# The first tile of taps takes the common path through HBM, half of x goes to ScalarE, and the opening is reordered

### What does this kernel compute?

```python
Cc = Bc * x * (exp(dtA) - 1) / A             # x (16, 128, 64, 2) read as complex
K  = 2 * einsum('chn,hnl->chl', Cc, exp(dtA[:, :, None] * ell)).real    # (16, 128, 1024)
h  = concatenate([K, txt], axis=1)           # (16, 160, 1024)
h  = h + layernorm(h) @ (attn_weight * block_mask).T
y  = layernorm(h)
h  = h + y @ ffn_kernel + bias + lora(gate, lora_A, lora_B)(y) + lora_shared(y)
```

### What does the change do?

The first block of taps (q = 0) is no longer a special case: its tile is stored, loaded and transposed like the others. For this its products come behind chunk 1 of tile 3 and not chunk 2, the transposes of tile 4 behind chunk 6 and not chunk 4, and the load follows the store at once in the queue. `ltmp` of block 0 moves from VectorE to GpSimd. ScalarE copies the four groups of c_im, with a semaphore of its own. On VectorE, `lo_tile1(4)` comes behind the turns of group 1 and `factors(2)`. The opening has another order on all queues but GpSimd's.

```diff
-        DIRECT = (0,)
+        DIRECT = ()
... sync: the loads, and the first tile of taps
+            sp.dma_start(b_nat[:, :, :], B).then_inc(b_in, 16)
             load_m(2)
+            nat1(1)
             load_m(3)
-            nat1(1)
+            load_m(4)
             load_w(2)
             load_w(3)
-            load_m(4)
+            load_w(4)
             load_m(5)
-            load_w(4)
             load_w(5)
             load_m(6)
             load_m(7)
-            sp.dma_start(b_nat[:, :, :], B).then_inc(b_in, 16)
...
                 for q in TAPS.get(g - 1, ()):
-                    taps_tile(q)
+                    if q:
+                        taps_tile(q)
...
                     store_taps(q)
+                    if q == 0:
+                        taps_tile(q)
... GpSimd
                 if q:
                     pool.wait_ge(l_ok, q)
+                else:
+                    pool.wait_ge(ci_ev, 4)
...
-                if q:
-                    other_factors(q)
+                other_factors(q)
... ScalarE
+            def c_im_out(g):
+                act.wait_ge(c_ok, g + 5)
+                S.activation(c_im[:, :, 4 * g:4 * g + 4], side[g % 2][:, :].rearrange("p (c h) -> p h c", c=4), ACT.Copy)\
+                 .then_inc(ci_ev, 1)
...
+            mean(0)
             hi_tile1(0)
             center(0)
             center(1)
             hi_weight(0)
+            mean(1)
+            hi_weight(1)
             act.wait_ge(turn1_ok, 1)
...
-            hi_weight(1)
-            mean(0)
             hi_tile1(1)
             center(2)
-            spread(0)
-            center(3)
             modes_out(0, 4, 0)
...
-            waves(0, ("decay",))
+            waves(0, ("decay", "low"))
             modes_out(4, 2, 1)
-            waves(0, ("low", "mid"))
+            waves(0, ("mid",))
             hi_tile1(2)
+            c_im_out(0)
+            c_im_out(1)
             waves(0, ("high",))
+            c_im_out(2)
+            c_im_out(3)
...
+                if g == 3:
+                    for q in TAPS[g][1:]:
+                        taps_out(q)
                 if g + 1 < T1:
                     hi_tile1(g + 1)
...
-                for q in TAPS.get(g, ())[1:]:
-                    taps_out(q)
+                if g != 3:
+                    for q in TAPS.get(g, ())[1:]:
+                        taps_out(q)
... VectorE
                 if m:
                     dve.wait_ge(ltmp_ok, QB * m)
+                else:
+                    dve.wait_ge(c_ok, 8)
...
-                if tile is not None:
-                    lo_tile1(tile)
                 V.tensor_tensor(left[q % 2][:, :, :, :], ...).then_inc(lmul_ok, 1)
-
-                if q == 0:
-                    V.tensor_tensor(ltmp[:, :, :, :], ...).then_inc(ltmp_ok, 1)
+                if tile is not None:
+                    lo_tile1(tile)
...
-            lo_weight(6)
             turns(0)
+            lo_weight(6)
+            newton(0)
             lo_weight(7)
-            newton(0)
             c_out(0)
...
-            c_out(4)
-            c_out(5)
             lo_tile1(2)
             add_rows1(1)
-            c_out(6)
-            c_out(7)
...
                     build(1)
                     raw_turns(TURNS[g])
+                    turns(TURNS[g])
+                    factors(2)
                     lo_tile1(4)
-                    turns(TURNS[g])
-                    build(2)
+                    sums(2)
... TensorE
-                if g >= 2:
+                if 2 <= g < 6:
                     pe.wait_ge(c_ev, g - 1)
+                if g >= 6:
+                    pe.wait_ge(ci_ev, g - 5)
...
-            quarter(0, 0, first)
-            block_sums(4)
+            quarter(0, 0, range(6))
             pe.wait_ge(m03_ok, 1)
             mode_transposes(0, 4)
+            block_sums(4)
             weight_tile(2)
-            quarter(0, 0, second)
+            quarter(1, 0, first)
+            quarter(0, 0, range(6, KC))
...
-            quarter(0, 3, range(2))
+            quarter(0, 3, range(6))
             pe.wait_ge(m45_ok, 1)
             mode_transposes(4, 2)
-            quarter(0, 3, range(2, KC // 2))
             c_transposes(0)
-            quarter(0, 3, second).then_inc(gemm_ok, 1)
+            quarter(0, 3, range(6, KC)).then_inc(gemm_ok, 1)
             c_transposes(1)
             c_transposes(2)
+            quarter(1, 3, first)
+            c_transposes(3)
+            c_transposes(4)
             tile_transposes(2)
-            c_transposes(3)
-            quarter(1, 3, first)
-            c_transposes(4)
             c_transposes(5)
             quarter(1, 3, second).then_inc(gemm_ok, 1)
...
-                        if k == {3: 2, EARLY: 5}.get(g, 3):
+                        if k == {3: 1, EARLY: 5}.get(g, 3):
                             for q in TAPS.get(g, ())[0:1]:
                                 tap_products(q)
-                        if k == 4:
+                        if k == (KC - 2 if g == 3 else 4):
                             tile_transposes(g + 1)
```

More of the change, by code:

```diff
@@ L227, in build_fusion_layer @@
         k_ok, k_ev = sem("k_ok"), sem("k_ev")
-        c_ok, c_ev = sem("c_ok"), sem("c_ev")
+        c_ok, c_ev, ci_ev = sem("c_ok"), sem("c_ev"), sem("ci_ev")
         k_out = [sem(f"k_out{i}") for i in range(2)]
@@ L799, in _ @@
             S.activation(par[:, 3, 0:N], par[:, 4, 0:N], ACT.Sin, scale=TWO_PI / 2).then_inc(sin1_ok, 1)
-            hi_weight(1)
-            mean(0)
             hi_tile1(1)
             center(2)
-            spread(0)
-            center(3)
             modes_out(0, 4, 0)
             hi_weight(2)
+            center(3)
+            center(4)
             hi_weight(3)
-            center(4)
-            mean(1)
+            spread(0)
+            spread(1)
             hi_weight(4)
             center(5)
-            spread(1)
             center(6)
             hi_weight(5)
-            hi_weight(6)
             center(7)
@@ L819, in _ @@
             root(1)
+            hi_weight(6)
             hi_weight(7)
-            waves(0, ("decay",))
+            waves(0, ("decay", "low"))
             modes_out(4, 2, 1)
-            waves(0, ("low", "mid"))
+            waves(0, ("mid",))
             hi_tile1(2)
+            c_im_out(0)
+            c_im_out(1)
             waves(0, ("high",))
+            c_im_out(2)
+            c_im_out(3)
             def shared_hi():
@@ L1041, in c_out @@
                 dve.wait_ge(c_ok, g + 1)
-                dst = (c_re, c_im)[g // 4]
-                V.tensor_copy(dst[:, :, 4 * (g % 4):4 * (g % 4) + 4],
+                V.tensor_copy(c_re[:, :, 4 * g:4 * g + 4],
                               side[g % 2][:, :].rearrange("p (c h) -> p h c", c=4)).then_inc(c_ev, 1)
@@ L1126, in factors @@
                  .then_inc(lmul_ok, 1)
-                if q == 0:
-                    V.tensor_tensor(ltmp[:, :, :, :],
-                                    c_im[:, HS * q:HS * (q + 1), :].unsqueeze(3).to_broadcast([P, HS, CH, NA]),
-                                    lead[:, 1, hs, :].unsqueeze(2).to_broadcast([P, HS, CH, NA]), ALU.mult).then_inc(ltmp_ok, 1)
+                if tile is not None:
+                    lo_tile1(tile)
             def sums(q):
@@ L1151, in _ @@
             mask_sums(2)
+            lo_weight(0)
             mask_sums(3)
-            lo_weight(0)
+            lo_weight(1)
             mask_weight(2)
-            lo_weight(1)
             mask_sums(4)
+            lo_tile1(1)
             mask_weight(3)
-            mask_sums(5)
-            lo_tile1(1)
             mask_weight(4)
             lo_weight(2)
+            mask_sums(5)
+            lo_weight(3)
             mask_sums(6)
-            lo_weight(3)
             mask_weight(5)
@@ L1166, in _ @@
             mask_weight(6)
-            dve.wait_ge(den_ok, 1)
-            V.reciprocal(A(14), A(14)).then_inc(recip_ok, 1)
             lo_weight(4)
@@ L1171, in _ @@
             lo_weight(5)
+            dve.wait_ge(den_ok, 1)
+            V.reciprocal(A(14), A(14)).then_inc(recip_ok, 1)
+            turns(0)
             lo_weight(6)
-            turns(0)
+            newton(0)
             lo_weight(7)
-            newton(0)
             c_out(0)
@@ L1482, in _ @@
             weight_tile(0)
+            weight_tile(1)
             block_sums(2)
-            weight_tile(1)
             tile_transposes(1)
             block_sums(3)
-            quarter(0, 0, first)
-            block_sums(4)
+            quarter(0, 0, range(6))
             pe.wait_ge(m03_ok, 1)
             mode_transposes(0, 4)
+            block_sums(4)
             weight_tile(2)
-            quarter(0, 0, second)
+            quarter(1, 0, first)
+            quarter(0, 0, range(6, KC))
+            weight_tile(3)
+            weight_tile(4)
             block_sums(5)
-            weight_tile(3)
-            quarter(1, 0)
+            quarter(1, 0, second)
+            quarter(1, 1, first)
```

(23 more changed lines are left out.)

### What did one profiled run look like?

How to read it: one execution, slowest core, us unless ns; L and a number is a source line. 1 busy time by engine, 2 the same in 40 slices (tenths; PEclk the granted TensorE clock), 3 DMA queues, 4 the chain that set the end, 5 groups by cost and what they waited for, 6 DMA issues and landing times.

```text
span 565.8 us, 8485 instructions
## 1 busy us (share of the span) xinstructions
PE 553.0 (98%) x3286; PEld 490.8 (87%) x3286; DVE 387.8 (69%) x611; ACT 292.1 (52%) x500; POOL 81.3 (14%) x139
## 2 busy tenths in 40 slices
PE   3999999999999999999999999999999999999998
PEld 2999888888888888888978899999999999999997
DVE  7996999999769999654479855555555445555322
ACT  3987367549435943455487943544543344544110
POOL 5884121121111122240100000000000000000000
PEclk9999999999999999999999999999999999999999
DMA  8941044332433348687565786656434554332301
GB/s 308 379 142 64 11 152 138 120 113 80 145 110 112 112 149 286 201 263 237 206 185 140 205 179 160 166 153 188 119 111 122 136 153 149 113 111 80 107 38 75
DMA packets 52359, 85.17 MB, mean 151 GB/s; under 512 B 5198, under 2 KB 38350, under 8 KB 52064
## 3 DMA queue, kind: packets, MB, share of 16 engines
q1 hardware_dynamic: 51984, 80.44, 46.5%
q0 software_dynamic: 336, 4.19, 2.2%
HBM read 42.67 MB, written 31.47 MB: 131 GB/s over the span
## 4 chain that ended last, share of the span: by engine, by line
PE 83%; DVE 8%; POOL 6%; issue 2%; DMA 0%; SPq 0%; ACT 0%; POOLq 0%; DVEq 0%
PE acc L1433 20%; PE acc L1435 20%; PE acc L1434 20%; PE side L1458 4%; PE tp L1433 3%; PE tp L1435 3%; PE tp L1434 3%; PE tp L1410 2%; POOL par L531 1%; PE side L1555 1%; PE side L1542 1%; POOL par L532 1%; PE acc L1656 1%; DVE right L1114 1%; DVE rtmp L1114 1%
## 5 line engine op out<-in xcount | busy, mean ns | idle before, releaser
L1433 PE MATMUL acc<-w_hi,d_hi 128*128 128x512 f32 (+3 forms) x672 | 247.5, 368 | 0.3 <-DVE d_lo L1009 0.2
L1435 PE MATMUL acc<-w_hi,d_lo 128*128 128x512 f32 (+3 forms) x672 | 241.2, 359 | 0.0
L1434 PE MATMUL acc<-w_lo,d_hi 128*128 128x512 f32 (+3 forms) x672 | 240.6, 358 | 0.0
L1435 PEld LDWEIGHTS acc<-w_hi,d_lo 128*128 128x128 f32 x672 | 126.3, 188 | 18.7
L1433 PEld LDWEIGHTS acc<-w_hi,d_hi 128*128 128x128 f32 x672 | 126.6, 188 | 11.5 <-DVE d_lo L1009 1.2
L1434 PEld LDWEIGHTS acc<-w_lo,d_hi 128*128 128x128 f32 x672 | 126.7, 188 | 10.2
L619 POOL TENSOR_TENSOR ltmp<-c_im,lead 128x1024 f32<-128x1024 f32 x15 | 31.5, 2101 | 147.0 <-DVE left L1138 106.9
L1032 DVE STREAM_TRANSPOSE dT<-q_t 128x1024 f32<-128x1024 f32 x20 | 46.0, 2298 | 9.7 <-DMA q_t<-d_t 9.2
L784 ACT ACTIVATE kst<-side 128x512 f32<-128x512 f32 x32 | 18.9, 598 | 55.4 <-PE side L1458 55.3
L1433 PE MATMUL tp<-w_hi,d_hi 128*128 128x256 f32 x160 | 45.0, 281 | 0.0
L1435 PE MATMUL tp<-w_hi,d_lo 128*128 128x256 f32 x160 | 45.0, 281 | 0.0
(11 more groups left out here) (197 smaller groups left out, 808.7 us busy)
## 6 DMA issues: line engine op xcount, KB each, us to landing
q_t<-d_t SPq DMA_DIRECT2D x80, 128.0 KB, 3.5
out_dram<-h_t SPq DMA_DIRECT2D x19, 512.0 KB, 3.8
taps<-kst SPq DMA_DIRECT2D x16, 512.0 KB, 4.1
h_t<-taps SPq DMA_DIRECT2D x16, 512.0 KB, 3.3
mid_x<-h_t SPq DMA_DIRECT2D x16, 512.0 KB, 3.9
h_t<-mid_x SPq DMA_DIRECT2D x16, 512.0 KB, 4.6
m_nat<-in_L_attn_mask_dram SPq DMA_DIRECT2D x8, 512.0 KB, 7.4
w_nat<-in_L_attn_weight_dram SPq DMA_DIRECT2D x8, 512.0 KB, 6.4
```

Source lines behind the costliest of these rows:

```text
L1433: mm(dst, l_hi, r_hi, start=start, stop=False)
L1434: mm(dst, l_hi, r_lo, start=False, stop=False)
L1435: return mm(dst, l_lo, r_hi, start=False, stop=stop)
```

### How fast was the old version?

| | |
|---|---|
| median of 3 runs | 567.84 us (567.53 to 568.99) |
| profiled execution: its own time, its span | 567.63 us, 565.8 us |
| TensorE matmul busy | 553.0 us (98%) |
| VectorE, ScalarE, GpSimd busy | 387.8, 292.1, 81.3 us |
| granted TensorE clock | 0.999 |
| TensorE's idle time in the first 20 us | 9.45 us |
| TensorE's idle time from 20 to 200 us | 0.39 us |

### Faster or slower?

New time over old: 1.0125, so slower.

The changed kernel took 575.11 us (median of 4 runs, 574.75 to 575.93) where the kernel before took 568.22 us beside it: a ratio of 1.0125, 95% interval 1.0113 to 1.0137, or 6.9 us slower. The forecast was 569.1 us with a range of 567.2 to 571.3 us.

The account below looks back on a forecast made before the run. TensorE was taken as the full engine, tile 4's start as set by VectorE's queue: 54.5 + 28.85 = 83.35 us, plus 13.75 us puts tile 5 at 97.1 us, 1.3 us later; 569.1 us forecast, between 567.2 and 571.3 us.

Parts of the forecast that it names:

- Where it acts, and what decides: At tile 4: VectorE's queue up to d_lo sets its start, HBM trip done before, TensorE carries the delay on.
- The opening: Ahead of the tables: VectorE's first table multiply was put at 54.5 us, an estimate, where it was 55.97 us.
- The sum of VectorE's queue: From the tables' start through tile 4's d_lo: 28.85 us in all, where it was 24.8 us.
- The arrival of TensorE: Ahead of tile 4: TensorE could be there at about 79.5 us and waits some 4 us for d_lo.
- The length of tile 4: From tile 4's start to tile 5's: 13.75 us, so tile 5 starts at 97.1 us.
- the 1.3 us forecast: At tile 5: start at 97.1 us against 95.84 us, 1.3 us later, carried by TensorE to the end.

Follow-up runs that it names:

- the kernel with 14: The changed kernel with GpSimd's ltmp of block 2 started only once VectorE has written left of block 2: 574.65 us, 1.0102 of the kernel before.

### Why was the prediction wrong?

The change sends the first tile of taps through HBM, and puts its low part, `lo_tile1(4)`, behind the turns and the first half of the next block's build in VectorE's queue. The kernel became 6.9 us slower (575.11 against 568.22 us, ratio 1.0125; 8.3 us between the profiled executions). The main cause is that place in VectorE's queue: with that order alone put back the changed kernel took 569.25 us, 1.0026 of the kernel before, 5.6 us less. In the changed kernel TensorE waited 5.65 us for that low part, then ran its next 12 matmuls at half clock, and carried the delay to the end.

- **Where it acts, and what decides: right.** The prediction said that VectorE's queue up to tile 4's low part would start tile 4, that the HBM trip would be done before, and that TensorE would carry the delay to the end. Tile 4's transposes waited for nothing, and with the direct product put back, so that nothing of tile 4's products goes through HBM, the kernel took 576.19 us, no less.
- **The opening: no cost, but its gain was mis-sized by 1.2 us.** The prediction had VectorE's first table multiply start at 54.5 us, where it was 55.97 us; it started at 55.69 us, 0.3 us earlier and not 1.5 us. No row supports the 54.5 us. TensorE gained only 0.14 us up to tile 2, and ScalarE, which makes the waves for the tables, stood idle for 2.52 us ahead of tile 2's high part, since the new order has the transposes of tile 2 at 50.04 us and not at 47.79 us, and its last waves are queued behind. Whether another order there would bring the tables forward was not tried. The new opening alone, with everything behind it as before, took 0.9993 of the time before (0.9984 to 1.0003).
- **The sum of VectorE's queue: too small by 3.4 us.** The prediction added up rows of the kernel before to 28.85 us; from the first table multiply at 55.69 us to the end of d_lo at about 88.0 us it was 32.3 us. Its terms were the right ones, and all but two had the right size. The rows were taken as if each could be moved as it is. But the change also moved `ltmp` of block 0 to GpSimd, beside VectorE's `rtmp` (1.22 became 2.98 us), and moved the turns to where GpSimd's `ltmp` of block 2 runs (0.70 became 2.33 us): 1.76 + 1.63 = 3.4 us. With both overlaps taken away the two were 1.22 and 0.69 us again and the kernel took 573.25 us against 575.11 us; `ltmp` then costs VectorE 1.14 us again. The trace before already had the sign, as GpSimd's `ltmp` of block 2 took 4.09 us there and 1.96 us in the blocks beside it:

```profile
76.46 4.09 POOL L619 TENSOR_TENSOR ltmp<-c_im,lead 128x1024 f32<-128x1024 f32 x1 [5.78 <-DVE left L1138]
```

- **The arrival of TensorE: wrong, without a cost of its own.** TensorE was to be ready for tile 4 at 79.5 us and was at 82.46 us. The 81.90 us of before less the 0.90 us that transposes save against the direct product is 81.0 us, so 79.5 us counted on 1.5 us from the opening, which gave 0.14 us, and tile 3 had a wait of 1.08 us. Tile 4's low part came later still, so the wait was 5.65 us where some 4 us were forecast.
- **The length of tile 4: too small by 2.4 us.** The prediction took 13.75 us from before; it was 16.17 us (88.11 to 104.28 us). The granted clock was 0.86 over the wait and 0.50, which is 1.2 GHz, over the 5.28 us behind it. With 23 matmuls whose output is overwritten put into the wait, the clock stayed at 1.00 and the kernel took 573.39 us. The prediction foresaw a wait of some 4 us and gave it no price beyond its length.

The three misses add up to 1.2 + 3.4 + 2.4 = 7.0 us in the trace. Tile 5 was forecast at 97.1 us and started at 104.28 us, 7.2 us later; the rest is the 0.1 us from the end of d_lo to TensorE's start. With the 1.3 us forecast that is the 8.4 us by which tile 5 moved. The step that failed is the sum: which queue decides was right, and its terms were taken from a schedule in which VectorE and GpSimd overlapped in other places and TensorE never stood still for long, while nothing was put down for the slow clock behind the wait.

The Trainium skill, page "SBUF — State Buffer", section "Who interferes with whom", says that a VectorE instruction with two SBUF inputs contends with a GpSimd instruction that reads SBUF, that a `tensor_scalar` can contend too, in a mode that takes both ports, and that the port pair is an exclusive lock: the one that comes second blocks. The trace agrees: `rtmp` stayed on VectorE until 64.3 us, 1.1 us past the end of GpSimd's `ltmp` at 63.25 us, the step of the turns, a `tensor_scalar`, until 81.46 us, 0.55 us past the end of the next overlapping `ltmp`, and d_lo, which reads one of its two inputs from PSUM, was not slowed beside `ltmp` (1.28 us).

The Trainium skill, page "TensorE: Matmul & The Clock Gate", section "What's actually happening", says that the throttled clock is the default and that activity releases it. Here too the trace agrees: the granted clock was 0.50 behind the idle time, and 1.00 when the same time was filled.

What stays open is why about 1.5 us (0.0026 of 568 us) are left with the old order put back. In its trace tile 5 starts at 97.45 us, 1.6 us later than before, after waits of 1.08 us at tile 3, 0.32 us at tile 4 and 1.07 us at tile 5. The first comes with `rtmp`, still 2.99 us long beside GpSimd's `ltmp`. The last may be the trip through HBM after all: the late transposes of tile 4 left VectorE idle for 2.34 us, and from there up to tile 5's low part its queue has no gap. A kernel with the old order and without the overlap, or with the old order and the direct product, was not tried.

### What carries over to other kernels?

When an instruction changes its place in a queue, ask which instructions of the other of VectorE and GpSimd it will newly run beside, and whether the trace shows such a pair stretched; a duration read in the old place need not hold in the new one. Price a wait of TensorE of several microseconds as the wait and a slow stretch behind it: here 5.65 us cost a further 2.4 us in the trace, and filling the wait won 1.7 us between the medians. And an item that the bottleneck engine waits for belongs ahead of work that is not wanted yet, even if the other engine then idles: VectorE stood still for 2.34 us in the faster order.

### What did the runs show of the hardware?

- An instruction's duration in the trace holds the time that it is blocked. GpSimd's `ltmp` shows 1.95, 3.00 or 4.08 us and VectorE's `rtmp` 1.22 or 2.98 us for the same work.
- The number of slow matmuls does not follow from the length of the wait. Behind 5.65 us of idle time 12 matmuls ran at the lower clock, behind 4.01 us it was 14 in one trace and 8 in another, and in the latter the clock was still 1.00 over the whole wait and fell 0.3 us behind its end. It changes between executions of one kernel too: the runs of the kernel with 14 have a granted clock of 0.994, 0.997, 0.994 and 0.994, and the one at 0.997 was 2 us faster. Behind waits of at most 1.08 us there was no slow matmul.
- Matmuls whose output is thrown away made a kernel faster, by 1.7 us between the medians.
